# Graph attention and expert layers on eight cores: all dot products on VectorE, node scores on GpSimd, early scale broadcast, split last layer

## The chip, the cores and the metric

The kernel runs on all 8 cores of one Trainium2 chip; each core computes 128 of the 1024 nodes of every batch, and no core waits for another. The metric is the device time of the slowest core in microseconds, the median of several executions. A core has TensorE (matrix products, fp32 sums in PSUM), VectorE, ScalarE, GpSimd, and the queue of SyncE, which here issues every DMA. Each engine works through its own instruction list in order, and only semaphores tie the lists together. So an instruction that waits also holds what stands behind it on its engine.

## The reference

For 8 batches of 1024 nodes with 128 features, a graph-attention block and then a dense mixture of 8 experts, both residual:

```python
x = x + gnn(layernorm(x), adj, W, a)
x = x + ffn(layernorm(x), Wr, br, W1, ..., Wo, bo)
# gnn
h = einsum('bnd,od->bno', x, W)
e = (h @ a_left)[:, :, None] + (h @ a_right)[:, None, :]
e = where(e > 0, e, 0.2 * e); e = where(adj == 0, -1e9, e)
return einsum('bij,bjd->bid', softmax(e), h)
# ffn: three layers per expert e, batch norm and relu after the first two
w = softmax(mean(x, axis=0) @ Wr + br)
y = einsum('bfeh,ehd->bfed', h2, Wo) + bo
return einsum('bfed,fe->bfd', y, w)
```

## The kernel before

Per batch b the right-hand node score is a dot product of every node's features with one vector (wr_b), scaled by the node's inverse deviation. A batch holds 8 tiles of 128 nodes, so that is 8 dots. `batch_stats` (L573) and `batch_variance` (L581) run on VectorE, `rstd` (L349) on GpSimd raises the variance to −1/2, `node_sums` (L586) makes the dots on VectorE. In batches 0 and 1 VectorE makes all eight; in batches 2 to 7 it makes four, while GpSimd's `weighted` (L340) multiplies the other four tiles by wr_b and `node_sums_rest` (L601) on VectorE sums the products. `node_scores` (L626) then gives r_kept, and `scaled` (L356) on GpSimd the normalised nodes xs.

On TensorE `row_scores` (L834 to L837) spreads r_kept over the rows and adds the mask; ScalarE's `rising` (L435) and VectorE's `scores` (L634) make the scores, ScalarE's `exponentials` (L444) the probabilities. TensorE transposes these (L851), ScalarE copies them out (probsT, L419), `attend` (L862) multiplies by xs, `project` (L872) by the weights, and `residual` (L646) adds own, the core's own rows. In step s the loop scores batch s+1, attends with batch s, and prepares batch s+2 on VectorE. Steps 3 and 4 also hold the `output_shifts` products (L978).

From step 7 the expert layers follow: 16 units k (expert k mod 8, half k // 8 of the 1024 tokens). `layer1` (L918 to L920) multiplies in three passes with operands split into a high and a low part of type fp32r: hi·hi, lo·hi, hi·lo. `layer2` (L934) and `layer3` (L939) multiply in plain fp32. The high part of W1 is made by ScalarE (`weights_hi`), the low part by GpSimd (`weights_lo`, L367); `weights_scaled` (L682) on VectorE multiplies W2 by a scale s2 that `second_scales` (L967) on TensorE spread over the rows in step 0. VectorE's `gate` (L696) makes a2_g from layer 2 for layer 3. Layer 3 of unit k stands two ticks behind its layer 2 in the later half.

What sets the order is the order of the calls, written out by hand in the block of each engine. SyncE's list begins small (parameters), x of batch 0 in two halves, adj(0), x(1), adj(1), own, x(2), adj(2), x(3), weights, adj(3). `keep_warm` passes on TensorE are fillers whose result is not used.

## Time and profile before

| | before |
|---|---|
| median of 3 runs (lowest, highest) | 111.26 us (110.56, 111.45) |
| the profiled execution | 111.66 us |
| span of its slowest core, core 7 | 109.9 us |
| spans of the eight cores | 106.4 to 109.9 us |
| busy TensorE, VectorE, ScalarE, GpSimd on core 7 | 93.0, 69.7, 61.7, 50.2 us |
| mean granted clock, core 7 | 0.984 |

Busy times per stretch of core 7, from the same profile:

| stretch, us | TensorE | VectorE | ScalarE | GpSimd | granted clock | GB/s |
|---|---|---|---|---|---|---|
| 0 to 17.5 | 10.01 | 11.30 | 7.15 | 11.04 | 0.94 | 257 |
| 17.5 to 36.8 | 16.32 | 17.53 | 14.42 | 15.92 | 0.96 | 263 |
| 36.8 to 54.4 | 15.73 | 17.12 | 13.67 | 14.38 | 1.00 | 62 |
| 54.4 to 66.7 | 10.92 | 6.80 | 8.99 | 8.17 | 1.00 | 1 |
| 66.7 to 109.9 | 40.05 | 16.91 | 17.46 | 0.71 | 1.00 | 13 |

The profiled execution is one run on the hardware; the span runs from the first to the last instruction of a core, and 1.76 us of its time lie outside. Records of pipelined instructions overlap, so busy times are upper figures. Rows of the chain follow the work that ended last back through what released it.

### The profile page before, as it was taken

To read this page: it belongs to the slowest core of one execution; us is meant where nothing else is said; L and a number is where in the kernel's file an instruction comes from. 1 tells how busy PE (TensorE), PEld (TensorE's weight loads), DVE (VectorE), ACT (ScalarE), POOL (GpSimd) and SP (SyncE) were. 2 spreads that over 40 slices of the span, in tenths; PEclk is the share of its full clock that TensorE was granted. 3 is DMA by queue.
4 is the path that set the end of the run, shared out by engine and by line. 5 is a ranking of instruction groups with operands and counts; after the bars stand their busy time and mean duration, and the time that the engine had idled before them with its cause. 6 is when DMAs were issued, how large, how long until landed. Compare 5 with 4: busy or idle time off the path is not lost.

```text
span 109.9 us, 1696 instructions; the slowest of 8 cores (106.4 to 109.9 us)
## 1 busy us (share of the span) xinstructions
PE 93.0 (85%) x524; PEld 70.6 (64%) x524; DVE 69.7 (63%) x236; ACT 61.7 (56%) x102; POOL 50.2 (46%) x51
## 2 busy tenths in 40 slices
PE   4952279989787779898997999999999999999980
PEld 4842179879676669696866776767555544555460
DVE  0279989896999999999747752343635503163370
ACT  4114652898659498795999645889621032322200
POOL 3719859989459796895944970200000000000000
PEclk9999985999999999999999999999999999999999
DMA  2599999999881480000000000000000000010002
GB/s 76 169 268 353 304 334 365 307 291 343 312 328 37 149 239 3 0 3 3 0 6 0 0 0 0 0 0 0 6 0 0 0 0 0 0 69 27 0 0 95
DMA packets 3320, 11.23 MB, mean 102 GB/s; under 512 B 368, under 2 KB 752, under 8 KB 3184
## 3 DMA queue, kind: packets, MB, share of 16 engines
q1 hardware_dynamic: 3312, 11.13, 31.1%
q8 instruction: 4, 0.07, 0.3%
q14 instruction: 4, 0.03, 0.1%
HBM read 10.61 MB, written 0.52 MB: 101 GB/s over the span
## 4 chain that ended last, share of the span: by engine, by line
PE 63%; DMA 10%; DVE 10%; issue 7%; ACT 3%; POOL 3%; SPq 2%; ACTq 0%; DVEq 0%
PE bank L934 12%; PE bank L939 11%; DMA own<-x_own 10%; PE bank L862 9%; PE bank L834 6%; PE bank L918 3%; PE bank L920 3%; PE bank L919 3%; PE bank L837 2%; PE bank L842 2%; DVE y_out L586 2%; ACT probsT L419 2%; PE bank L851 2%; POOL x_rstd L363 1%; PE bank L978 1%
## 5 line engine op out<-in xcount | busy, mean ns | idle before, releaser
L475 ACT ACTIVATE a<-bank,bn_t,bn_s 128x512 f32<-128x512 f32 x16 | 12.5, 780 | 18.2 <-PE bank L920 18.1
L862 PE MATMUL bank<-probsT,xs 128*128 128x128 f32 x128 | 16.1, 279 | 2.9 <-ACT probsT L419 2.9
L862 PEld LDWEIGHTS bank<-probsT,xs 128*128 128x128 f32 x128 | 15.0, 192 | 4.3 <-issue 4.2
L349 POOL TENSOR_TENSOR n_rstd<-n_var,minus_half 128x8 f32<-128x8 f32 x8 | 13.2, 1644 | 7.5 <-DVE n_var L581 7.4
L696 DVE SCALAR_TENSOR_TENSOR a_g<-bank,neg_t,route_b 128x512 f32<-128x512 f32 x9 | 6.8, 751 | 13.7 <-PE bank L934 10.9
L934 PE MATMUL bank<-a,w_raw 128*128 128x512 f32 x30 | 15.4, 595 | 0.0
L356 POOL TENSOR_TENSOR xs<-x_t,n_rstd 128x1024 f32<-128x1024 f32 x8 | 15.4, 1925 | 0.0
L435 ACT ACTIVATE slope_part<-bank,l_col 128x1024 f32<-128x1024 f32 x8 | 8.9, 1117 | 9.9 <-PE bank L837 9.8
L834 PE MATMUL bank<-ident,r_kept 128*128 128x128 f32 x64 | 9.3, 292 | 5.5 <-DVE r_kept L626 5.1
L939 PE MATMUL bank<-a_g,w_raw 128*128 128x512 f32 x28 | 13.6, 592 | 0.0
L573 DVE BATCH_NORM_STATS2 n_stats<-x_t 128x6 f32<-128x256 f32 x32 | 11.8, 413 | 2.7 <-DMA x_t<-x_pairs 2.5
L834 PEld LDWEIGHTS bank<-ident,r_kept 128*128 128x128 f32 x64 | 7.6, 147 | 6.4 <-DVE r_kept L626 5.8
L586 DVE CUSTOM_DVE_ANT_0 y_out<-x_t,wr_b 128x128 f32<-128x128 f32 x40 | 11.7, 326 | 0.0
L918 PE MATMUL bank<-xT_hi,w_hi 128*128 128x512 f32 x16 | 10.5, 655 | 0.8 <-POOL w_lo L367 0.8
L426 ACT ACTIVATE mask<-adj_t,big 128x1024 bf16<-128x1024 int32 x8 | 9.3, 1160 | 3.0 <-DMA adj_t<-adj 3.0
L634 DVE CUSTOM_DVE_ANT_0 score<-bank,slope_part 128x1024 f32<-128x1024 f32 x8 | 9.7, 1213 | 0.3 <-ACT slope_part L435 0.3
L444 ACT ACTIVATE probs<-score,neg_max 128x1024 f32<-128x1024 f32 x8 | 9.3, 1158 | 1.1 <-DVE neg_max L634 1.1
L340 POOL TENSOR_TENSOR xw<-x_t,wr_b 128x512 f32<-128x512 f32 x6 | 7.8, 1298 | 2.9 <-DMA x_t<-x_pairs 2.9
L419 ACT ACTIVATE probsT<-bank 128x512 f32<-128x512 f32 x16 | 8.6, 596 | 0.0
L851 PE MATMUL bank<-ident,probs 128*128 128x128 f32 x64 | 8.3, 273 | 0.0
L934 PEld LDWEIGHTS bank<-a,w_raw 128*128 128x128 f32 x30 | 5.4, 190 | 4.5 <-issue 3.4
L842 PE MATMUL bank<-ident 128*128 128x128 f32 x36 | 6.8, 362 | 1.6 <-POOL ident L328 1.6
(122 smaller groups left out, 157.9 us busy)
## 6 DMA issues: line engine op xcount, KB each, us to landing
adj_t<-adj SPq DMA_DIRECT2D x8, 512.0 KB, 9.0
x_t<-x_pairs SPq DMA_DIRECT2D x7, 512.0 KB, 9.2
w_raw<-weights SPq DMA_DIRECT2D x1, 1536.0 KB, 16.7
x_t<-x_pairs SPq DMA_DIRECT2D x2, 256.0 KB, 5.1
own<-x_own SPq DMA_DIRECT2D x1, 512.0 KB, 10.8
out_T<-y_out SPq DMA_DIRECT2D x1, 256.0 KB, 2.1
out_T<-y_out SPq DMA_DIRECT2D x2, 128.0 KB, 2.3
small<-smalls SPq DMA_DIRECT2D x1, 117.0 KB, 2.5
```

Of the source, the lines that this page charges most:

```text
L349: tt(n_rstd[:, b % 3], n_var[:, b % 2], minus_half[:, 0:T], ALU.pow).then_inc(n_rstd_ready, 1)
L356: tt(xs[:, b % XS_SLOTS].rearrange("p (t e) d -> p t e d", e=2), pair_view(x_t[:, b % X_SLOTS]), n_rstd[:, b % 3].rearrange("p (t e) -> p ...
L419: return nc.scalar.activation(dst, src, ACT.Copy)
L475: nc.scalar.activation(a1[:, k % A1_SLOTS], bank[:, k % 2], ACT.Relu, bias=bn_t[:, e:e + 1], scale=bn_s[:, e:e + 1]).then_inc(a1_ready, 1)
L573: last = v.bn_stats(n_stats[:, b % 2, t], x_t[:, b % X_SLOTS, t * 2 * D:(t + 1) * 2 * D])
L586: return v.tensor_tensor_reduce(products, pair_view(x_t[:, b % X_SLOTS])[:, t // 2, t % 2], weights, 1.0, 0.0, ALU.mult, ALU.add, out)
L834: mm(rb[:, t * P:(t + 1) * P], r_kept[:, b % 2, t:t + 1].to_broadcast([P, P]), ident[:], start=(t % 4 == 0), stop=False, is_transpose=True)
L851: last = nc.tensor.transpose(bank[:, 2 + h, t * P:(t + 1) * P], probs[:, b % 2, q * P:(q + 1) * P], ident[:])
L862: last = mm(attT_ps, xs[:, b % XS_SLOTS, t], probsT[:, b % 2, t * P:(t + 1) * P], start=(t == 0), stop=(t == T - 1))
L918: mm(bank[:, k % 2], w1_hi[:, cols], xT_hi[:, half(h)], start=True, stop=False)
L934: mm(bank[:, 2 + k % 2], w_raw[:, 1, e * P:(e + 1) * P], a1[:, k % A1_SLOTS], start=True, stop=True).then_inc(z2_ready, 1)
L939: mm(bank[:, 6 + h], w_raw[:, 2, e * P:(e + 1) * P], a2_g[:, k % G_SLOTS], start=False, stop=(k in (E - 1, LAST - 2))).then_inc(y_psum, 1)
```

## The change

All eight dots of every batch are made on VectorE (`node_sums` to T); `weighted`, `node_sums_rest` and the tile xw are gone. From batch 2 on, `node_scores` runs on GpSimd, between `rstd(b)` and `scaled(b-1)`; the factor KEEP moves into wr_b. In the start `scores(0)` stands behind `node_scores(1)`. The load order changes, `second_scales` goes ahead of `row_scores(0)`, and `row_scores` waits for the mask only ahead of its mask products. `weights_hi` is made in two halves, `weights_scaled` goes behind `normalise(2)` and `residual(6)`. Layer 3 of units 6 to 13 is computed like layer 1: W_o and a2_g are split, and three fp32r passes take the place of one fp32 product.

```diff
-DVE_TILES = [8, 8, 4, 4, 4, 4, 4, 4]
+        SPLIT = range(EARLY, LAST - 1)
...
@block.sync
-            sp.dma_start(small[:], smalls).then_inc(small_loaded, 16)
             for i, part in enumerate((x_first_loaded, x_loaded[0])):
...
+                if i == 0:
+                    sp.dma_start(small[:], smalls).then_inc(small_loaded, 16)
+            load_x(1)
             load_adj(0)
-            load_x(1)
             load_adj(1)
+            load_x(2)
             sp.dma_start(own[:], x_own).then_inc(own_loaded, 16)
-            load_x(2)
...
@block.gpsimd
-            def weighted(b):
...
+            def node_scores(b):
+                pool.wait_ge(n_rstd_ready, b + 1)
+                pool.wait_ge(r_raw_ready, b + 1)
+                pool.wait_ge(rb_psum, b - 1)
+                tt(r_kept[:, b % 2], r_raw[:, b % 2], n_rstd[:, b % 3], ALU.mult).then_inc(r_ready, 1)
...
             def weights_lo(part):
-                pool.wait_ge(w_hi_ready, 1)
+                pool.wait_ge(w_hi_ready, part + 1)
...
             rstd(1)
-            weighted(2)
             scaled(0)
             for b in range(2, B + 1):
                 if b < B:
                     rstd(b)
+                    node_scores(b)
                 scaled(b - 1)
-                if b + 1 < B:
-                    weighted(b + 1)
...
             rstd2(3)
+            pool.wait_ge(wo_hi_ready, 1)
+            await_xn2(pool, B - 1)
+            tt(wo_lo[:], w_raw[:, 2], wo_hi[:].bitcast(F32), ALU.subtract).then_inc(wo_lo_ready, 1)
...
@block.scalar
-            copy(wr_b[:], bank[:, 6, 0:D]).then_inc(wr_ready, 1)
+            nc.scalar.activation(wr_b[:], bank[:, 6, 0:D], ACT.Copy, scale=KEEP).then_inc(wr_ready, 1)
...
+            copy_s2(0)
+            copy_s2(1)
             act.wait_ge(consts, 3)
             non_edges(0)
...
+                if s == B - 2:
+                    weights_hi(0)
                 if s + 1 < B:
                     rising(s + 1)
...
                 if s == B - 2:
-                    weights_hi()
+                    weights_hi(1)
...
@block.vector
+            def last_weights_hi():
+                dve.wait_ge(w_loaded, 16)
+                v.tensor_copy(wo_hi[:], w_raw[:, 2]).then_inc(wo_hi_ready, 1)
+            def split(k):
+                dve.wait_ge(gate_ready, k + 1)
+                if k >= EARLY + 2:
+                    dve.wait_ge(y_psum, k - 1)
+                v.tensor_copy(a2_hi[:, k % 2], a2_g[:, k % G_SLOTS]).then_inc(g_hi_ready, 1)
+                dve.wait_ge(g_hi_ready, k - EARLY + 1)
+                v.tensor_tensor(a2_lo[:, k % 2], a2_g[:, k % G_SLOTS], a2_hi[:, k % 2].bitcast(F32), ALU.subtract).then_inc(g_lo_ready, 1)
...
+            batch_stats(0, range(TP // 2))
             dve.wait_ge(small_loaded, 16)
...
-            batch_stats(0)
+            batch_stats(0, range(TP // 2, TP))
...
-            node_sums(1, range(1, DVE_TILES[1]))
-            scores(0)
+            node_sums(1, range(1, T))
             own_sum(1)
-            node_sums_rest(1)
             own_score(1)
             node_scores(1)
+            scores(0)
...
                 if s == B - 1:
-                    weights_scaled()
                     normalise(2)
                 residual(s - 1)
+                if s == B - 1:
+                    weights_scaled()
                 if s + 2 < B:
-                    node_sums(s + 2, range(3, DVE_TILES[s + 2]))
+                    node_sums(s + 2, range(3, T))
...
             tokens_lo(2)
+            last_weights_hi()
             residual(B - 1)
...
                 gate(k)
+                if k in SPLIT:
+                    split(k)
...
@block.tensor
             def layer3(k):
...
+                pe.wait_ge(wo_lo_ready, 1)
+                pe.wait_ge(g_hi_ready, k - EARLY + 1)
+                mm(bank[:, 6 + h], wo_hi[:, cols], a2_hi[:, k % 2], start=False, stop=False)
+                mm(bank[:, 6 + h], wo_lo[:, cols], a2_hi[:, k % 2], start=False, stop=False)
+                pe.wait_ge(g_lo_ready, k - EARLY + 1)
+                mm(bank[:, 6 + h], wo_hi[:, cols], a2_lo[:, k % 2], start=False, stop=(k in (E - 1, LAST - 2))).then_inc(y_psum, 1)
...
             keep_warm(6)
+            second_scales()
+            keep_warm(4)
             row_scores(0)
             pe.wait_ge(own_loaded, 16)
+            pe.wait_ge(s2_b_ready, 2)
...
                 transpose_probs(s)
-                if s == 0:
-                    second_scales()
```

In the queue of SyncE the first loads stood like this before:

```order
L296 DMA small<-smalls 128x234
L300 DMA x_t<-x_pairs 128x512 x2
L294 DMA adj_t<-adj 128x1024
L288 DMA x_t<-x_pairs 128x1024
L294 DMA adj_t<-adj 128x1024
L305 DMA own<-x_own 128x1024
L288 DMA x_t<-x_pairs 128x1024
L294 DMA adj_t<-adj 128x1024
```

and stand like this now (x_t of 128x512 is a half of batch 0, of 128x1024 a whole batch):

```order
L301 DMA x_t<-x_pairs 128x512
L304 DMA small<-smalls 128x234
L301 DMA x_t<-x_pairs 128x512
L291 DMA x_t<-x_pairs 128x1024
L297 DMA adj_t<-adj 128x1024 x2
L291 DMA x_t<-x_pairs 128x1024
L309 DMA own<-x_own 128x1024
L297 DMA adj_t<-adj 128x1024
```

x(1) moved ahead of adj(0), x(2) ahead of own, and small behind the first half of x(0).

On GpSimd one turn of the loop, with the part of the next, was before:

```order
L349 TENSOR_TENSOR n_rstd<-n_var,minus_half 128x8
L356 TENSOR_TENSOR xs<-x_t,n_rstd 128x1024
L340 TENSOR_TENSOR xw<-x_t,wr_b 128x512
L349 TENSOR_TENSOR n_rstd<-n_var,minus_half 128x8
L356 TENSOR_TENSOR xs<-x_t,n_rstd 128x1024
```

and is now:

```order
L340 TENSOR_TENSOR n_rstd<-n_var,minus_half 128x8
L347 TENSOR_TENSOR r_kept<-r_raw,n_rstd 128x8
L354 TENSOR_TENSOR xs<-x_t,n_rstd 128x1024
L340 TENSOR_TENSOR n_rstd<-n_var,minus_half 128x8
L347 TENSOR_TENSOR r_kept<-r_raw,n_rstd 128x8
```

xw is gone, and xs of batch b−1 stands behind r_kept of batch b, which waits for the last dot of that batch.

On TensorE one tick of the expert layers in the later half was before (layer 1, layer 3, layer 2):

```order
L918 MATMUL bank<-xT_hi,w_hi 128x512
L919 MATMUL bank<-xT_hi,w_lo 128x512
L920 MATMUL bank<-xT_lo,w_hi 128x512
L939 MATMUL bank<-a_g,w_raw 128x512
L934 MATMUL bank<-a,w_raw 128x512
```

and is now:

```order
L917 MATMUL bank<-xT_hi,w_hi 128x512
L918 MATMUL bank<-xT_hi,w_lo 128x512
L919 MATMUL bank<-xT_lo,w_hi 128x512
L944 MATMUL bank<-a_hi,wo_hi 128x512
L945 MATMUL bank<-a_hi,wo_lo 128x512
L947 MATMUL bank<-a_lo,wo_hi 128x512
L933 MATMUL bank<-a,w_raw 128x512
```

Three passes stand where one product stood, in the same place of the tick.

## Rows read from the trace of the kernel before

**Rows 1.** Chain of work that ended last, core 7, start: start us, us, what.
```profile
3.51 10.84 DMA own<-x_own
...
15.16 2.59 PE bank L842 x14
...
17.75 1.50 PE bank L834 x8
```

**Rows 2.** The page's GB/s moved, in 40 equal slices of 2.75 us.
```profile
GB/s 76 169 268 353 304 334 365 307 291 343 312 328 37 149 239 3 0 3 3 0 6 0 0 0 0 0 0 0 6 0 0 0 0 0 0 69 27 0 0 95
```

**Rows 3.** Timelines of TensorE, core 1 then core 3: start us, us, instruction.
```profile
13.55 0.77 PE L995 MATMUL bank<-ident,own 128*128 128x128 f32 x5 [1.68 <-DMA own<-x_own]
...
14.15 1.73 PE L842 MATMUL bank<-ident 128*128 128x128 f32 x14
...
13.85 1.33 PE L995 MATMUL bank<-ident,own 128*128 128x128 f32 x5 [0.85 <-DMA own<-x_own]
...
18.43 1.46 PE L834 MATMUL bank<-ident,r_kept 128*128 128x128 f32 x8 [0.27 <-DVE r_kept L626]
```

**Rows 4.** The same chain, core 7, one step of the loop.
```profile
35.80 0.98 DVE r_kept L626
...
36.82 1.09 PE bank L834 x8
...
40.12 2.02 PE bank L862 x16
...
42.26 0.79 PE bank L978 x8
```

**Rows 5.** Timeline of core 7, GpSimd (POOL) beside VectorE (DVE).
```profile
35.45 1.29 POOL L340 TENSOR_TENSOR xw<-x_t,wr_b 128x512 f32<-128x512 f32 x1
...
35.72 1.05 DVE L626 SCALAR_TENSOR_TENSOR r_kept<-r_raw,n_rstd 128x8 f32<-128x8 f32 x1
...
39.72 1.91 POOL L356 TENSOR_TENSOR xs<-x_t,n_rstd 128x1024 f32<-128x1024 f32 x1
...
39.99 1.21 DVE L634 CUSTOM_DVE_ANT_0 score<-bank,slope_part 128x1024 f32<-128x1024 f32 x1
```

**Rows 6.** The same chain, change of stage.
```profile
56.61 0.89 PE bank L851 x8
...
58.17 0.95 ACT w_hi L419
...
59.20 1.27 POOL w_lo L367
...
62.14 1.32 DVE xn L670
...
64.94 1.78 PE bank L862 x16
```

**Rows 7.** The same chain, expert layers.
```profile
96.30 0.23 PE bank L919
...
96.76 0.86 PE bank L939 x2
```

**Rows 8.** Timeline of core 7, GpSimd, start.
```profile
12.71 1.69 POOL L349 TENSOR_TENSOR n_rstd<-n_var,minus_half 128x8 f32<-128x8 f32 x1
```

**Rows 9.** Groups of the page: line, operation, count, busy us and mean ns.
```profile
L573 DVE BATCH_NORM_STATS2 n_stats<-x_t 128x6 f32<-128x256 f32 x32 | 11.8, 413 | 2.7 <-DMA x_t<-x_pairs 2.5
...
L586 DVE CUSTOM_DVE_ANT_0 y_out<-x_t,wr_b 128x128 f32<-128x128 f32 x40 | 11.7, 326 | 0.0
...
L626 DVE SCALAR_TENSOR_TENSOR r_kept<-r_raw,n_rstd 128x8 f32<-128x8 f32 x8 | 4.8, 605 | 0.1
...
L601 DVE TENSOR_REDUCE r_raw<-xw 128x4 f32<-128x512 f32 x6 | 4.0, 674 | 0.0
```

**Rows 10.** Timeline of core 7, ScalarE, change of stage.
```profile
60.41 0.29 ACT L419 ACTIVATE attT<-bank 128x128 f32<-128x128 f32 x1
```

**Rows 11.** Groups by line and shape, VectorE, expert layers.
```profile
L696 DVE SCALAR_TENSOR_TENSOR a_g<-bank,neg_t,route_b 128x512 f32<-128x512 f32 x9 | 6.8, 751 | 13.7 <-PE bank L934 10.9 <-PE bank L939 1.7 <-issue 1.1
...
L725 DVE TENSOR_TENSOR y_out<-bank,yc_T 128x512 f32<-128x512 f32 x2 | 1.4, 686 | 0.1
```

More of the change, by code:

```diff
@@ L78, in gat_moe @@
         w1_lo = sb("w1_lo", [P, E * P], F32R)
+        wo_hi = sb("wo_hi", [P, E * P], F32R)
+        wo_lo = sb("wo_lo", [P, E * P], F32R)
         s2_b = sb("s2_b", [P, E * P])
@@ L230, in gat_moe @@
         gate_ready = sem("gate_ready")
+        g_hi_ready = sem("g_hi_ready")
+        g_lo_ready = sem("g_lo_ready")
+        wo_hi_ready = sem("wo_hi_ready")
+        wo_lo_ready = sem("wo_lo_ready")
         y_psum = sem("y_psum")
@@ L380, in _ @@
             rstd(0)
-            pool.wait_ge(wr_ready, 1)
-            weighted(1)
             tt(bn_s[:, 0:E], bn_t[:, 0:E], minus_half[:, 0:E], ALU.pow).then_inc(bn_step, 1)
@@ L482, in relu2, with weights_hi @@
                 nc.scalar.activation(a2[:, k], bank[:, 2 + k % 2], ACT.Relu, bias=bn_t[:, E + e:E + e + 1]).then_inc(a2_ready, 1)
-            def weights_hi():
+            def weights_hi(part):
                 act.wait_ge(w_loaded, 16)
-                copy(w1_hi[:], w_raw[:, 0]).then_inc(w_hi_ready, 1)
+                copy(w1_hi[:, half(part)], w_raw[:, 0, half(part)]).then_inc(w_hi_ready, 1)
             def copy_s2(h):
@@ L594, in node_sums @@
                     last.then_inc(r_raw_ready, 1)
-            def node_sums_rest(b):
-                if DVE_TILES[b] == T:
-                    return
-                dve.wait_ge(xw_ready, sum(n < T for n in DVE_TILES[:b + 1]))
-                v.tensor_reduce(r_raw[:, b % 2, DVE_TILES[b]:], xw[:, b % 2, 0:(T - DVE_TILES[b]) * D].rearrange("p (t d) -> p t d", d=D), AX_X,
-                                ALU.add).then_inc(r_raw_ready, 1)
             def own_sum(b):
@@ L623, in node_scores @@
                 dve.wait_ge(r_raw_ready, b + 1)
-                if b >= 2:
-                    dve.wait_ge(rb_psum, b - 1)
-                v.scalar_tensor_tensor(r_kept[:, b % 2], r_raw[:, b % 2], KEEP, n_rstd[:, b % 3], ALU.mult,
-                                       ALU.mult).then_inc(r_ready, 1)
+                v.tensor_tensor(r_kept[:, b % 2], r_raw[:, b % 2], n_rstd[:, b % 3], ALU.mult).then_inc(r_ready, 1)
             def scores(b):
@@ L756, in _ @@
             batch_variance(2)
-            node_sums(2, range(1, DVE_TILES[2]))
+            node_sums(2, range(1, T))
             own_sum(2)
-            node_sums_rest(2)
             for s in range(1, B):
@@ L769, in _ @@
                     own_score(s + 1)
-                    node_scores(s + 1)
                 if s in (5, 7):
@@ L835, in row_scores @@
                        stop=False, is_transpose=True)
+                if b == 0:
+                    pe.wait_ge(neg_ident_ready, 1)
+                pe.wait_ge(mask_ready, b + 1)
                 for h in range(2):
@@ L937, in layer3 @@
                 e, h = unit(k)
-                pe.wait_ge(gate_ready, k + 1)
-                mm(bank[:, 6 + h], w_raw[:, 2, e * P:(e + 1) * P], a2_g[:, k % G_SLOTS], start=False,
-                   stop=(k in (E - 1, LAST - 2))).then_inc(y_psum, 1)
+                cols = slice(e * P, (e + 1) * P)
+                if k not in SPLIT:
+                    pe.wait_ge(gate_ready, k + 1)
+                    mm(bank[:, 6 + h], w_raw[:, 2, cols], a2_g[:, k % G_SLOTS], start=False, stop=False).then_inc(y_psum, 1)
+                    return
+                pe.wait_ge(wo_lo_ready, 1)
[4 more added lines that the diff above has]
+                mm(bank[:, 6 + h], wo_hi[:, cols], a2_lo[:, k % 2], start=False, stop=(k in (E - 1, LAST - 2))).then_inc(y_psum, 1)
             def last_layer2():
```

27 lines of the change are left out of this document (4 added, 23 removed).

## The prediction

> **What bounds the kernel now.** I read the chain of work that ended last, in order of time, and then the timelines of the engines at the places where that chain changes hands. Core 7 is the slowest core, so its rows carry the sum. The chain falls into four stretches, and the reader should see a different limit in each.
>
> *Start (to 17.75 us).* The chain hangs on one load: own lands 10.84 us after it was handed to its queue, at 14.35. TensorE, which works in program order, then does five transposes and 14 filler passes (keep_warm) before the row scores of batch 1 begin at 17.75 [rows 1]. By then the DMA queue is full: the loads run at 304 to 365 GB/s in the slices from 11 to 19 us [rows 2]. How long TensorE takes from own to the row scores differs by core. The five transposes take 0.77 us on core 1 and 1.33 us on core 3 [rows 3]: the granted clock is at its full level, 2.4 GHz, in the first and at 1.2 GHz in the second, after a pause in which TensorE had nothing to do but wait for own.
>
> *The loop (17.75 to 54 us).* Step s scores batch s+1 and attends with batch s. In the step from 36.82 the chain runs row scores, slope_part and the copy of probsT on ScalarE, attention at 40.12 for 2.02 us, and at 42.26 the shift products, so the next row scores could start at 43.05 [rows 4]. Just before, however, the row scores wait for VectorE: r_kept takes 0.98 us on the chain at 35.80 [rows 4], though it is a 128x8 operation. The timeline shows why: GpSimd's weighted product xw started at 35.45 for 1.29 us, and r_kept, which reads two SBUF tensors, ended just as xw did. The score pass at 39.99, which reads PSUM and one SBUF tensor, keeps its 1.21 us beside GpSimd's xs [rows 5]. So VectorE stalls on GpSimd for two-SBUF-input work only.
>
> *The change of stage (57.5 to 66.7 us).* The chain goes w_hi 0.95, w_lo 1.27, x_rstd, xn 1.32, and the attention of batch 7 runs only from 64.94 [rows 6], because tokens(2) stands ahead of it on TensorE and waits for xn.
>
> *The expert layers (from 66.7 us).* TensorE is back to back. A layer-1 pass takes 0.23 us and a unit has three of them; an fp32 layer-3 product takes 0.86 us [rows 7].
>
> **The change, part by part.** The sum is made against the profiled execution, 111.66 us (its span is 109.9); the median of the runs shown is 111.26, 0.4 lower.
>
> *Load order.* x(2) now stands ahead of own. One load of 512 KB at the mean of the three GB/s entries around it (about 334) [rows 2] is 0.524 MB / 334 GB/s = 1.6 us, so own lands at about 15.9 on core 7. x(1) comes 1.6 us sooner, but that does not release the row scores. From own to the row scores it is 2.3 us at the full clock (core 1: the fillers end at 14.15 + 1.73, the transposes began at 13.55) and 4.6 us at half (core 3: 18.43 − 13.85) [rows 3]; core 7 needed 3.4 (17.75 − 14.35) [rows 1]. TensorE is idle longer than before, so the half clock is the nearer row for the slowest core; I take 4.0. Row scores of batch 1: 15.9 + 4.0 = 19.9, against 17.75: **+2.2 us**, bounds 0.5 (full clock) and 2.8 (half).
>
> *node_scores(1) ahead of scores(0).* GpSimd goes straight from n_rstd(1) to xs, so r_kept of batch 1, which reads two SBUF tensors, can be held for all of xs (1.91 us) as r_kept is held by xw in [rows 5]. n_rstd(1) ends at 12.71 + 1.69 = 14.4 [rows 8]; r_kept then ends at 16.3 and scores(0), 1.21 us, at 17.6. That is under 19.9, so it costs nothing; with the clock up and an early load it would be the limit, which is why the lower bound above is not below zero.
>
> *Dot products.* Six batches get four more dots each and lose the reduction: 4 x 0.326 = 1.30 us more per step, 0.674 less, and r_kept (mean 0.605) goes to GpSimd [rows 9]. VectorE's work per step is unchanged to 0.02 us by these rows. One score pass, four statistics and eight dots are 1.21 + 4 x 0.41 + 8 x 0.33 = 5.5 us by rows whose records overlap in time, so this is the most they take. What goes is the stall: r_kept is now ready before the score pass of the step, and xw is gone. xs stays, but it is queued behind r_kept(b), hence behind the last dot of batch b, and falls on the score pass and the statistics, which do not stall [rows 5]. GpSimd loses 6 products and gains 6 tiny ones. What ends last next is the ring on TensorE and ScalarE: 42.26 − 36.82 = 5.44 us per step without the shift products, 6.2 with them [rows 4]. From the row scores of batch 1 to those of batch 4 there are three steps, 36.82 − 17.75 = 19.07 us now [rows 1, 4]; at 5.44 each they take 16.3, and I add 0.5 for the own_rows products and the first half-clock passes: **−2.3 us**, bounds −1.5 and −2.8. The steps to batches 5 and 6 carry the shift products and already run at the ring's length, so nothing is gained there; nor in the last one.
>
> *Early scale broadcast.* second_scales leaves step 0 and goes ahead of row_scores(0), where TensorE had only fillers and a wait. In step 0 it stood beside the probsT copies. 0, and it makes the pause before own no shorter.
>
> *w_hi in halves, weights_scaled after the residual.* w_lo(0) and x_rstd(2) no longer wait for the end of w_hi at 59.1 [rows 6]. ScalarE's total is the same, so exp(7) and attT, 60.41 to 60.70 [rows 10], stay, and that now ends last. Allowing 0.25 for the layer-1 unit ahead, project (two passes, 0.22), eight transposes (0.89) [rows 6], three layer-1 passes (0.70), two more transposes (0.22) and three passes (0.70) put the attention of batch 7 at 63.7, against 64.94: **−1.2 us**. Bounds: −0.3 if the second w_lo (1.27) holds xn as the first holds it now, −1.6 if attT comes half a microsecond sooner.
>
> *Layer 3 in split precision.* Eight units (6 to 13) trade a 0.86 us product for three passes of 0.23 [rows 7]: 8 x (0.86 − 0.70) = **−1.3 us**. VectorE pays a gate (0.751), a copy and a subtraction of 128x512 per unit. The nearest row for both is the 128x512 output add, 0.686 [rows 11], so at most 2.12 us per unit, under the 2.26 us that TensorE needs (3 x 0.23 + 3 x 0.23 + 0.86); a third layer stands 2.9 us behind its second, so latency is covered. The Trainium skill ("VectorE: DVE Perf Modes", the perf-mode tier table) lists fp32 copies at about half the time of two-input operations; as an estimate from that page the copy would be nearer 0.35, and the sum the same. Without cover (VectorE pacing) this term is 0.
>
> Sum: 2.2 − 2.3 − 1.2 − 1.3 = −2.6; 111.66 − 2.6 = 109.1, and less the 0.4 between this execution and the median, **108.7 us**.
>
> **Rivals.**
> *A. The start costs less.* The clock stays up while TensorE waits for own, as on core 1 [rows 3]; then +0.5 instead of +2.2: 107.0 us. Against it: one slow core of eight is enough to lose it, and the pause grows. Chance 0.18.
> *B. The start is not won back.* Half clock (+2.8), a loop that gives back 2.0, the lower bound of the change of stage (−0.3) and the full tail (−1.3): −0.8, so 111.26 − 0.8 = 110.5 us, within 1%. For it: own is on the chain already. Against it: the ring rows leave no other limit in the loop. Chance 0.14.
> *C. Slower: the dots collide with xs.* If r_kept on GpSimd came late, xs (1.9 us) would fall on the next batch's dots in each of the six steps. A stall is as long as what is left of xs, so at most 1.9 us; at half of that, as r_kept shows under xw [rows 5], 1.0 us, VectorE's step goes from 5.5 to 6.5 against the ring's 5.44 to 6.2, about +0.7, six times, +4.2: 108.7 + 4.2 = 112.9 us. It decides from the point at which xs ends after the first dot, which stands 1.21 + 4 x 0.41 = 2.8 us behind the last dot of the batch before [rows 5, 9]; xs, behind a small product that I take at 0.2, ends 2.1 behind it. The Trainium skill ("SBUF — State Buffer", SBUF: two separate sides) says that VectorE work with two SBUF inputs and GpSimd work that reads SBUF lock each other out for the whole instruction; the trace agrees, since r_kept ended with xw after 1.05 us. Chance 0.05.
> *D. The split does not pay.* VectorE paces the expert layers or the waits between passes leave gaps; the tail stays as it is: 108.7 + 1.3 = 110.0 us. Against it: 2.12 is under 2.26. Chance 0.05.
>
> **How the numbers follow.** The forecast has 0.58, A 0.18, B 0.14, D 0.05, C 0.05. The range from 106.9 to 110.3 takes in A, the forecast with its bounds and D, and leaves out most of B and all of C, about 2 in 10. About 1% is what a measurement of this kernel can tell from no change: 110.15 to 112.37. Faster: the forecast, A and half of D and of the edge of B, 0.80. Within 1%: most of B and the rest of D, 0.15. Slower: C, 0.05.
>
> **What would show it.** In the changed kernel's profile: own landing near 15.9 and the row scores of batch 1 near 19 to 20 on the slow cores; steps of about 5.4 us without and 6.2 with shift products; no r_kept on VectorE after batch 1, and dots of about 0.3 us with none near 1.8; the attention of batch 7 not waiting for xn; layer-3 units of 0.7 us, and expert layers 1.3 us shorter from the first layer-2 product to the end. The prediction is wrong if row scores still wait for r_kept in the loop, if VectorE's gates end a TensorE wait in the tail, or if own's landing does not move.

## The result and the profile after

| | before | after |
|---|---|---|
| median of the runs side by side (lowest, highest) | 111.36 us (110.56, 112.85) | 108.03 us (106.24, 109.22) |
| ratio, with its 95% interval | | 0.960 (0.947 to 0.973) |
| the profiled execution | 111.66 us | 107.05 us |
| span of its slowest core, core 7 | 109.9 us | 105.3 us |
| spans of the eight cores | 106.4 to 109.9 us | 102.9 to 105.3 us |

The forecast was 108.7 us. The ratio leaves out two disturbed executions of the changed kernel, 109.01 and 109.22, so that two are left, 106.24 and 107.05; 0.960 of 111.36 is 106.9 us. The forecast had the direction and the stages, and was too cautious by 0.7 us against the median, by 1.8 against the ratio. The page of the changed kernel, core 7: busy time and share, the granted clock and the GB/s in slices of 2.63 us (the GB/s answer to [rows 2]).

```profile
PE 92.3 (88%) x540; PEld 73.9 (70%) x540; DVE 73.3 (70%) x289; ACT 61.5 (58%) x103; POOL 46.6 (44%) x52
...
PEclk9999997599999999999999999999999999999999
...
GB/s 25 220 255 338 274 342 372 302 290 364 321 140 204 195 174 237 0 0 0 3 0 6 0 0 0 0 0 0 0 0 6 0 0 3 0 0 100 0 0 100
```

VectorE is busy 3.6 us longer in a shorter span, TensorE's share rises from 85% to 88%, and the clock still dips once, at the start. The chain of work that ended last, core 7 (start us, us, what), at the places of [rows 1, 4, 6, 7]:

```profile
4.34 11.51 DMA own<-x_own
...
16.65 2.42 PE bank L842 x14
19.07 1.67 PE bank L831 x8
...
35.62 0.87 PE bank L831 x8
...
61.90 1.78 PE bank L862 x16
63.69 0.86 PE bank L933 x2
...
95.32 0.23 PE bank L944
...
102.08 0.79 DVE y_out L719 x2
```

own lands at 4.34 + 11.51 = 15.85 us. There is no r_kept on the chain any more, nor w_lo, nor VectorE's xn of [rows 6]; an earlier xn, ScalarE's, is on it with 0.72 us from 52.10. From the marks of the two profiles, stretch by stretch on core 7 (starts of row scores by TensorE's timeline, which stand up to 0.2 us ahead of the chain's):

| stretch | before, us | after, us | difference | predicted |
|---|---|---|---|---|
| to the row scores of batch 1 | 17.54 | 18.86 | +1.3 | +2.2 |
| to those of batch 4 (three steps) | 19.28 | 16.60 | −2.7 | −2.3 |
| to those of batch 7 (three steps) | 17.56 | 17.24 | −0.3 | 0 |
| to the attention of batch 7 | 10.56 | 9.20 | −1.4 | −1.2 |
| from the first layer-2 product to the last output add | 39.69 | 38.39 | −1.3 | −1.3 |
| rest (the last store) | | | −0.3 | 0 |
| sum | | | −4.6 (of the span) | −2.6 |

The two terms of the later stages came out to 0.2 us. The start cost 0.9 us less than its term, and the loop gave 0.7 more than its own, counting the steps to which the prediction gave nothing.

What became of VectorE and GpSimd in the loop, core 7's timeline (start us, us, instruction), against [rows 5]:

```profile
27.93 1.21 DVE L621 CUSTOM_DVE_ANT_0 score<-bank,slope_part 128x1024 f32<-128x1024 f32 x1
...
28.14 0.20 POOL L347 TENSOR_TENSOR r_kept<-r_raw,n_rstd 128x8 f32<-128x8 f32 x1 [1.05 <-issue]
...
28.30 1.91 POOL L354 TENSOR_TENSOR xs<-x_t,n_rstd 128x1024 f32<-128x1024 f32 x1
...
30.77 0.27 DVE L584 CUSTOM_DVE_ANT_0 y_out<-x_t,wr_b 128x128 f32<-128x128 f32 x1
```

xs ends at 30.21, ahead of the first dot; it falls on the score pass and the statistics, which keep their lengths. The node scores take 0.20 us on GpSimd and are ready at 28.34, where the row scores that need them start at 30.23.

The groups of the page and of the groups by shape (count, busy us, mean ns of one, idle before them) that answer to [rows 9, 11]:

```profile
L584 DVE CUSTOM_DVE_ANT_0 y_out<-x_t,wr_b 128x128 f32<-128x128 f32 x64 | 15.0, 283 | 0.3 <-ACT wr_b L490 0.3
...
L571 DVE BATCH_NORM_STATS2 n_stats<-x_t 128x6 f32<-128x256 f32 x32 | 11.7, 413 | 4.9 <-DMA x_t<-x_pairs 4.9
...
L683 DVE SCALAR_TENSOR_TENSOR a_g<-bank,neg_t,route_b 128x512 f32<-128x512 f32 x9 | 6.7, 749 | 2.6 <-PE bank L933 1.9 <-PE bank L940 0.5
L698 DVE TENSOR_TENSOR a_lo<-a_g,a_hi 128x512 fp32r<-128x512 f32 x8 | 5.5, 693 | 0.3
...
L696 DVE CAST a_hi<-a_g 128x512 fp32r<-128x512 f32 x8 | 3.4, 427 | 0.9 <-PE bank L947 0.7
```

A dot takes 283 ns on the mean where it took 326: the longest of the 64 takes 306, while one of the 40 before took 1845. The split costs VectorE 0.75 + 0.43 + 0.69 = 1.87 us per unit, under the 2.12 allowed and under TensorE's 2.24 (the prediction wrote 2.26, but its terms add up to 2.24, and that is what a unit takes on the chain). The Trainium skill ("VectorE: DVE Perf Modes", the perf-mode tier table), by which the copy was estimated at 0.35, had its direction right: 0.43 against 0.69 for the subtraction of the same shape.

### The profile page after: what moved, and what is told of

The parts are those of the page before. It is cut to its first block, busy times and chain, and to the rows that moved or that the text cites. A ratio compares the mean times of both kernels' runs of the same rounds, so it can differ in the third digit from the quotient of the medians.

```text
span 105.3 us, 1794 instructions; the slowest of 8 cores (102.9 to 105.3 us)
## 1 busy us (share of the span) xinstructions
PE 92.3 (88%) x540; PEld 73.9 (70%) x540; DVE 73.3 (70%) x289; ACT 61.5 (58%) x103; POOL 46.6 (44%) x52
## 4 chain that ended last, share of the span: by engine, by line
PE 68%; DMA 11%; issue 8%; ACT 6%; SPq 3%; DVE 1%; ACTq 0%; DVEq 0%
PE bank L862 13%; PE bank L933 12%; DMA own<-x_own 11%; PE bank L831 6%; PE bank L940 5%; PE bank L917 4%; PE bank L919 4%; ACT probsT L416 4%; PE bank L918 4%; PE bank L837 3%; PE bank L842 2%; PE bank L947 2%; PE bank L944 2%; PE bank L945 2%; ACT slope_part L432 2%
## 5 line engine op out<-in xcount | busy, mean ns | idle before, releaser
L472 ACT ACTIVATE a<-bank,bn_t,bn_s 128x512 f32<-128x512 f32 x16 | 12.4, 777 | 16.6 <-PE bank L919 16.6
L584 DVE CUSTOM_DVE_ANT_0 y_out<-x_t,wr_b 128x128 f32<-128x128 f32 x64 | 15.0, 283 | 0.3 <-ACT wr_b L490 0.3
L917 PE MATMUL bank<-xT_hi,w_hi 128*128 128x512 f32 x16 | 10.5, 656 | 0.0
L842 PE MATMUL bank<-ident 128*128 128x128 f32 x44 | 8.8, 376 | 1.6 <-POOL ident L331 1.6
L842 PEld LDWEIGHTS bank<-ident 128*128 128x128 f32 x44 | 8.2, 283 | 1.6 <-POOL ident L331 1.6
L831 PEld LDWEIGHTS bank<-ident,r_kept 128*128 128x128 f32 x64 | 8.1, 152 | 0.0
L633 DVE SCALAR_TENSOR_TENSOR x<-bank,row_rcp,own 128x128 f32<-128x128 f32 x8 | 2.8, 350 | 7.3 <-PE bank L872 6.5
L683 DVE SCALAR_TENSOR_TENSOR a_g<-a,neg_t,route_b 128x512 f32<-128x512 f32 x6 | 4.3, 750 | 4.9 <-PE bank L940 2.6
## 6 DMA issues: line engine op xcount, KB each, us to landing
w_raw<-weights SPq DMA_DIRECT2D x1, 1536.0 KB, 17.5
```

Of the source, the lines that this page charges most:

```text
L472: nc.scalar.activation(a1[:, k % A1_SLOTS], bank[:, k % 2], ACT.Relu, bias=bn_t[:, e:e + 1], scale=bn_s[:, e:e + 1]).then_inc(a1_ready, 1)
L584: return v.tensor_tensor_reduce(products, pair_view(x_t[:, b % X_SLOTS])[:, t // 2, t % 2], weights, 1.0, 0.0, ALU.mult, ALU.add, out)
L831: mm(rb[:, t * P:(t + 1) * P], r_kept[:, b % 2, t:t + 1].to_broadcast([P, P]), ident[:], start=(t % 4 == 0), stop=False, is_transpose=True)
L842: mm(bank[:, 5, 0:P], ident[:], ident[:], start=True, stop=True)
L917: mm(bank[:, k % 2], w1_hi[:, cols], xT_hi[:, half(h)], start=True, stop=False)
```

## The experiments

Each kernel is the changed one with one thing undone or moved, or the kernel before with one thing of the change. Beside the time I read the starts of the row scores on TensorE, batch by batch, on the cores whose granted clock stayed at its full level (2.4 GHz), since a core that falls to half (1.2 GHz) at the start blurs the first step. On such cores the changed kernel takes 15.75 us from the row scores of batch 1 to those of batch 4, and 17.25 from there to batch 7. In the kernel before, core 1 takes 17.12 and 17.55; it is the quickest there, as cores 6 and 2, also at the full clock, take 17.69 and 19.14 for the first three steps. The mean of all eight cores is 18.0 us before and 16.0 after.

**The dots, back to half of them.** Is it the headline of the change, all dots on VectorE, that won the loop? The product goes back behind xs on GpSimd, the reduction to VectorE.

```
+                if b + 1 < B:
+                    weighted(b + 1)
...
-                    node_sums(s + 2, range(3, T))
+                    node_sums(s + 2, range(3, DVE_TILES[s + 2]))
...
+                if s + 2 < B:
+                    node_sums_rest(s + 2)
```

> The changed kernel with GpSimd's weighted product xw and VectorE's reduction back for batches 2 to 7 (four dots each instead of eight); r_kept stays on GpSimd and the load order stays as changed. Tells apart which half of the loop's edit won. Theory (the move of r_kept won, the product alone costs little): xw stands behind r_kept and xs on GpSimd, from 2.1 to 3.4 us after the last sum, and reaches the dots, which begin 2.8 us after it; one dot of each batch is stalled by about 0.5 us, and the three steps from the row scores of batch 1 to those of batch 4 take 15.75 to 17.0 us on a core with the clock at its full level (15.75 in the changed kernel); time 107 to 108.3. Rival (the dots on VectorE won): the steps go back to the 17.1 us that core 1 of the kernel before shows, or above, and the time to 108.4 or more.

Measured: 107.20 us, ratio 0.960 (0.954 to 0.967), the ratio of the changed kernel itself; 15.75 and 17.25 us on core 1. Timeline of its core 1:

```profile
30.86 0.20 POOL L366 TENSOR_TENSOR r_kept<-r_raw,n_rstd 128x8 f32<-128x8 f32 x1 [0.28 <-POOL n_rstd L359]
31.02 1.92 POOL L373 TENSOR_TENSOR xs<-x_t,n_rstd 128x1024 f32<-128x1024 f32 x1
...
32.67 1.04 PE L864 MATMUL bank<-ident,r_kept 128*128 128x128 f32 x8
32.88 1.31 POOL L350 TENSOR_TENSOR xw<-x_t,wr_b 128x512 f32<-128x512 f32 x1
33.40 0.94 DVE L606 CUSTOM_DVE_ANT_0 y_out<-x_t,wr_b 128x128 f32<-128x128 f32 x1
```

The product does hold a dot, for 0.94 us instead of 0.28. But the node scores r_kept are ready at 31.06 and the row scores start at 32.67: 1.6 us of slack takes such a stall up. Taking the product out and making all eight dots on VectorE is worth nothing here, in these steps.

**The node scores back on VectorE**, the dots left as changed: off GpSimd's list and onto VectorE's.

```
                     rstd(b)
-                    node_scores(b)
...
                     own_score(s + 1)
+                    node_scores(s + 1)
```

> The changed kernel with the node scores r_kept of batches 2 to 7 back on VectorE, ahead of each step's statistics; all eight dots stay on VectorE and the weighted product stays out. GpSimd's xs then follows the inverse deviation directly and falls on the dots, which read two SBUF tensors. Theory (VectorE stalls for the whole of xs): each step gains up to 1.9 us of stalled dots, one dot of each batch shows near 2 us instead of 0.28, VectorE's step becomes 7 us or more against the ring's 5.4 to 6.2, and the row scores of batch 4 come 2 to 5 us later than in the changed kernel (16.55 us behind those of batch 1); time 110 to 114. Rival (only the weighted product was in the way, and xs has room): the steps stay at 5.4 us without shift products and the time within 0.5 us of 107.

Measured: 113.9 to 118.5 us in four executions. On core 1, whose clock is 1.000, the steps take 19.36 and 19.60 us, +3.6 and +2.35, and its span goes from 103.6 to 109.9. Core 1's timeline:

```profile
33.50 1.90 POOL L354 TENSOR_TENSOR xs<-x_t,n_rstd 128x1024 f32<-128x1024 f32 x1
...
33.57 1.99 DVE L583 CUSTOM_DVE_ANT_0 y_out<-x_t,wr_b 128x128 f32<-128x128 f32 x1
...
37.72 0.16 DVE L615 TENSOR_TENSOR r_kept<-r_raw,n_rstd 128x8 f32<-128x8 f32 x1
...
37.93 1.09 PE L833 MATMUL bank<-ident,r_kept 128*128 128x128 f32 x8 [1.88 <-DVE r_kept L615]
```

r_kept itself takes 0.16 us, yet the row scores wait 1.88 us for it: xs no longer queues behind the last dot and falls on the next batch's, one of which takes 1.99 us. This is rival C's mechanism, and its price per step was too small: over the six steps core 1 loses 6.0 us, 1.0 per step and 2.1 in the dearest (7.32 where it was 5.22), where 0.7 was worked out. On three other cores two dots of batch 7 are held one after the other, and that step takes 9.0 to 9.3 us. The Trainium skill ("SBUF — State Buffer", SBUF: two separate sides) says that VectorE work with two SBUF inputs and GpSimd work that reads SBUF exclude each other for whole instructions; the trace agrees, 1.99 us of dot beside 1.90 us of xs, and 1.21 us for the score pass beside xs, as without it.

**Only the node scores moved, in the kernel before**, onto GpSimd's list ahead of xs.

```
                     rstd(b)
+                    node_scores(b)
                 scaled(b - 1)
...
                     own_score(s + 1)
-                    node_scores(s + 1)
```

> The kernel before with one thing of the change alone: r_kept of batches 2 to 7 on GpSimd, between the inverse deviation and xs (its constant factor folded into the dot weights). The weighted product, the reduction, the load order, the scales in step 0, the whole w_hi and the fp32 layer 3 stay. Theory (this move, not the dots, is what the loop's edit won): on a core at the full clock the three steps from the row scores of batch 1 to those of batch 4 take about 16.4 us (17.1 on core 1 of the kernel before, 16.4 with the scales back in step 0), the three to batch 7 take 17.25 (17.55 before), and the time falls by about 1.0 us: 110.3, a ratio of 0.991. Rival (the dots on VectorE are needed as well, as part of the stall goes with xw): the steps stay within 0.2 us of 17.1 and 17.55 and the time within 0.4 us of before.

Measured: 110.47 us, ratio 0.989 (0.985 to 0.994), so −1.2 us; 16.38 to 16.80 us on the eight cores, where they were 17.12 to 19.28, and 17.25. The rival falls: this one small instruction, on another engine's queue, carries all of the later steps' 0.3 us and most of the earlier steps' gain. The mean of the eight cores falls from 18.0 to 16.5 us, 1.5 of the 2.0 us that the whole change gives; against core 1 alone it is about half.

**The scales back in step 0.** The rest turned up in the run from which I expected nothing.

```
-            keep_warm(6)
-            second_scales()
-            keep_warm(4)
+            keep_warm(14)
...
                 transpose_probs(s)
+                if s == 0:
+                    second_scales()
...
                 copy_pT(s, 1)
+                if s == 0:
+                    copy_s2(0)
+                    copy_s2(1)
```

> The changed kernel with the broadcast of the second scales back in step 0, behind the transposes of the probabilities, and 14 filler passes where it stood. Theory (it had no part in the time, before or after): row scores of batches 1, 2 and 4 where they are in the changed kernel, within 0.3 us from the same start; time 106 to 108. Rival (it shortens step 0): the step from the row scores of batch 1 to those of batch 2, 5.1 us at the full clock, grows by the broadcast's products, 0.5 us or more.

Measured: 108.44 us, ratio 0.970 (0.964 to 0.976). The rival is right, one step later than it said: from the row scores of batch 2 to those of batch 3 every core takes 6.05 us instead of 5.42, and those at the full clock 16.40 to batch 4 instead of 15.75. The chain of its core 5 shows where:

```profile
19.78 0.65 ACT probsT L416 x2
...
20.63 1.10 ACT s_b L416 x2
21.73 0.78 ACT mask L423
...
22.62 1.26 ACT probs L441 x2
```

The two copies of the spread scales stand on ScalarE between the copies of probsT and the exponentials of batch 1, and ScalarE is part of the ring. The products on TensorE were free, as the prediction had it: the step in which they stand, to the row scores of batch 2, takes 5.11 to 5.14 us at the full clock, with them and without. The copies were not free. So 15.75 becomes 16.40, near the 16.38 to 16.80 of the kernel with only r_kept moved: the two moves together account for these three steps.

**The scales early, alone, in the kernel before** (the same move the other way; its diff is that part of the change).

> The kernel before with the early broadcast of the second scales alone: its products ahead of the row scores of batch 0 with fillers behind them, its two copies ahead of the first non-edges on ScalarE. Theory from the run with the scales back in step 0 (there the two copies, 1.1 us on ScalarE, stood on the chain ahead of the exponentials of batch 1 and cost 0.64 us): the three steps to batch 4 get up to 0.65 us shorter, 16.5 to 16.9 on a core at full clock, and the time up to 0.65 lower: 110.6 to 111.3. Rival (in the kernel before r_kept on VectorE is what the row scores wait for, so the copies are covered): the steps and the time stay within 0.2 us, as the prediction had it.

Measured: 111.48 us, ratio 0.995 (0.990 to 1.000): at most a small gain, at the edge of the noise. On three cores the three steps take 16.6 us, on the others 17.2 to 18.2, and on all eight the row scores of batch 4 still wait 0.40 to 0.70 us for r_kept. TensorE's row scores of batch 4, its core 0:

```profile
35.63 1.09 PE L833 MATMUL bank<-ident,r_kept 128*128 128x128 f32 x8 [0.56 <-DVE r_kept L625]
```

Both expectations hold in part: with r_kept still on VectorE the wait behind it takes back some of what the copies give.

**Layer 3 in fp32 again.**

```
-        SPLIT = range(EARLY, LAST - 1)
+        SPLIT = range(0)
...
-            last_weights_hi()
```

> The changed kernel with every layer-3 product of units 6 to 13 in fp32 again, and without the copies and subtractions that split its operands. Theory (TensorE bounds the tail): eight products go back from three passes of 0.23 to one of 0.86, 8 x (0.86 - 0.69) = 1.3 to 1.4 us more from the first layer-2 product to the end (38.30 us in the changed kernel, so 39.6), time 108.4. Rival (VectorE's two extra operations per unit took back a part, or the wait between the passes did): the stretch grows by 0.7 or less. Nothing ahead of 63.7 us should move in either case.

Measured: 109.33 us, ratio 0.976 (0.969 to 0.983). Its chain, core 7:

```profile
62.34 1.78 PE bank L858 x16
64.12 0.86 PE bank L929 x2
...
103.81 0.79 DVE y_out L716 x2
```

From 64.12 to 103.81 are 39.69 us, against 38.39 with the split: +1.30, as from the attention of batch 7 backwards nothing changes. VectorE's copies cost the tail nothing; the rival falls. The time is 0.9 us above the one expected, but not by this stretch: the attention of batch 7 stands 9.20 us behind its row scores, as in the changed kernel.

**w_hi in one piece again.**

```
-                copy(w1_hi[:, half(part)], w_raw[:, 0, half(part)]).then_inc(w_hi_ready, 1)
+                copy(w1_hi[:], w_raw[:, 0]).then_inc(w_hi_ready, 1)
...
-                if s == B - 2:
-                    weights_hi(0)
...
-                    weights_hi(1)
+                    weights_hi(0)
```

> The changed kernel with w_hi copied in one piece again, at the place where it stood before, behind the non-edges of ScalarE's step 6; weights_scaled stays where the change put it. Theory (w_hi, w_lo and x_rstd in a row held xn): the attention of batch 7 comes 0.9 to 1.3 us later than in the changed kernel, counted from the row scores of batch 7 (9.20 us there, 10.5 in the kernel before), time 108.0 to 108.4. Rival (the gain of this stretch came from weights_scaled, which now stands behind the residual on VectorE): the stretch stays within 0.3 us of 9.2.

Measured: 108.50 us, ratio 0.967 (0.958 to 0.976). Its chain, core 4:

```profile
57.26 0.96 ACT w_hi L416
...
58.29 1.28 POOL w_lo L365
...
63.35 1.78 PE bank L860 x16
```

The row scores of batch 7 start at 53.34 there, so the stretch takes 10.01 us, against 9.20 and 10.56: the halves are worth 0.8 of the 1.36 us. What gives the other 0.55 was not tried by itself, but the traces point to weights_scaled. In the kernel before, core 7, it stands on VectorE beside GpSimd's x_rstd, and xn waits for that; below them the x_rstd of this run, core 4:

```profile
59.77 1.78 DVE L682 TENSOR_TENSOR w_raw<-w_raw,s_b 128x1024 f32<-128x1024 f32 x1
...
60.43 1.68 POOL L363 TENSOR_TENSOR x_rstd<-x_var,minus_half 128x2 f32<-128x2 f32 x1
...
62.14 1.72 DVE L670 TENSOR_SCALAR xn<-x,x_stats,x_rstd 128x128 f32<-128x128 f32 x2 [0.59 <-POOL x_rstd L363]
...
59.52 0.70 POOL L361 TENSOR_TENSOR x_rstd<-x_var,minus_half 128x2 f32<-128x2 f32 x1
```

x_rstd takes 1.67 to 1.69 us on all eight cores before, and 0.69 to 0.71 here and in the changed kernel, where weights_scaled stands behind the residual and TensorE no longer waits for xn. The other moves leave this stretch as it was: with the product back, the scales back, own first or no split, TensorE's timeline has 9.0 to 9.1 us for it, as in the changed kernel, and with only r_kept or only the scales moved 10.4 to 10.5, as before.

**own ahead of x(2) again.** Now the start.

```
-            load_x(2)
             sp.dma_start(own[:], x_own).then_inc(own_loaded, 16)
+            load_x(2)
```

> The changed kernel with one line moved back: own is loaded ahead of x(2). Theory (own's landing sets the row scores of batch 1): own lands near 14.3 us instead of 15.85 on the slowest core; what ends last ahead of the row scores is then the first score pass, which ended at 17.1 in the changed kernel, so they begin at 17.1 to 17.8 instead of 19.07, and the whole is 1.3 to 2.0 us shorter than the changed kernel (107.05 profiled): 105.0 to 105.8. Rival (x(2) is what the loop needs): the row scores of batch 1 come earlier, but those of batch 4 stay at 35.6, since VectorE gets x(2) 1.6 us later, and the time stays at 107.

Measured: 106.52 us, ratio 0.952 (0.945 to 0.958). The row scores of batch 1 begin at 16.69 to 17.98 us on all cores, much as expected, but the span falls less: on five cores the steps to batch 4 now take 16.15 to 17.57 us. Chain of its slowest core, core 1:

```profile
15.53 13.49 DMA x_t<-x_pairs
29.04 0.07 DVE n_stats L571
```

This load is x(4), issued when the slot of batch 0 comes free and queued behind 1.5 MB of weights; VectorE waits 2.4 us for it. Both theories have a part: own's place costs the start, and behind it stands the load queue, though it is x(4) that is late and not x(2).

**own first, and the weights later.**

```
-            sp.dma_start(w_raw[:].rearrange("p w n -> p (w n)"), weights.rearrange("p w e n -> p (w e n)")).then_inc(w_loaded, 16)
...
                 load_adj(b)
+                if b == 5:
+                    sp.dma_start(w_raw[:].rearrange("p w n -> p (w n)"), weights.rearrange("p w e n -> p (w e n)")).then_inc(w_loaded, 16)
```

> The changed kernel with own ahead of x(2), and with the 1.5 MB of expert weights loaded behind x(5) and the mask of batch 5 instead of ahead of the mask of batch 3. Theory (with own first, x(4) sets the row scores of batch 4 on the slowest cores: on core 1 it was issued at 15.53, landed 13.49 us later behind the weights, and VectorE waited for it to 29.04): x(4) comes about 1.5 MB / 330 GB/s = 4.6 us sooner, no VectorE wait for a load of x stands in the loop, all cores take 15.8 us from the row scores of batch 1 to those of batch 4, the spread between the cores shrinks to that of their starts (1.3 us), and the slowest core is 0.8 to 1.8 us shorter than with own first alone (104.5): time 104.5 to 105.7. Rival 1 (VectorE's late start, by x(2), is what holds it, not the queue behind the weights): row scores of batch 4 stay at 34 and above on several cores, time 106.3. Rival 2 (the weights now come late): TensorE's shift products of step 4 or ScalarE's w_hi wait for them, and the time rises above 107.

Measured: 105.72 us, ratio 0.947 (0.943 to 0.952). All cores but one take 15.77 or 15.78 us (the other 16.32), spans are 102.5 to 103.5, and nothing waits for the weights.

**The fillers ahead of the wait for own.** How much of the start is the clock?

```
             row_scores(0)
 
+            keep_warm(7)
             pe.wait_ge(own_loaded, 16)
...
             last.then_inc(ownT_psum, 1)
-            keep_warm(7)
```

> The changed kernel with the 14 filler passes that stand between own's transposes and the row scores of batch 1 moved ahead of the wait for own, into the pause of up to 2.1 us in which TensorE waited for it. Nothing else moves. Theory (on the slowest cores the start costs more than own's lateness because the granted clock fell to half behind that pause, and because 1.7 to 2.4 us of fillers stand on the chain): own still lands at 15.9, the clock stays at its full level on every core, the transposes take 0.77 us and the row scores of batch 1 begin at 16.7 to 17.5 instead of 18.86 on core 7; time 105.0 to 106.5, with row scores of batch 4 at 34 or later where x(4) is late. Rival (the clock is not the matter; row scores 1 wait for the score pass or for r_kept anyway): they stay at 18 or later on the slow cores and the time at 107.

First what the changed kernel does. TensorE's timeline and the windows (us; busy of TensorE, its weight loads, VectorE, ScalarE, GpSimd with counts; granted clock; DMA share; GB/s), its core 7, then the timeline of core 1:

```profile
15.89 0.77 PE L1005 MATMUL bank<-ident,own 128*128 128x128 f32 x5 [1.89 <-DMA own<-x_own]
16.49 2.58 PE L842 MATMUL bank<-ident 128*128 128x128 f32 x14
...
15.50:16.70 1.20, 0.81 (x7) 0.81 (x8) 1.20 (x2) 0.70 (x2) 0.44 (x1) 1.00 1.14 379
16.70:17.50 0.80, 0.80 (x8) 0.80 (x7) 0.80 (x4) 0.80 (x3) 0.00 (x0) 0.79 0.85 271
17.50:18.30 0.80, 0.80 (x6) 0.80 (x5) 0.80 (x3) 0.80 (x1) 0.00 (x0) 0.50 1.25 430
...
15.93 0.77 PE L1005 MATMUL bank<-ident,own 128*128 128x128 f32 x5 [0.70 <-DMA own<-x_own]
16.54 1.73 PE L842 MATMUL bank<-ident 128*128 128x128 f32 x14
```

After a pause of 1.89 us core 7 still runs the transposes at the full clock; it falls to half only under the fillers, which take 2.58 us instead of 1.73. In slices of 0.2 us the clock is 1.00 up to 17.0, 0.89 in the next and 0.50 from 17.2, about 1.3 us after the transposes began, and it is back at 1.00 from 20.6; so the row scores of batch 1 run at half as well, 1.88 us instead of 1.04. After a pause of 0.70 us, on core 1, it does not fall. Of the eight cores of this profile the three with pauses of 1.89 to 2.46 us fall and the five with 0.70 to 1.18 do not. But the length of this pause alone does not decide: core 2 of the kernel before paused for 2.12 us and kept 1.00. With the fillers in the pause:

```profile
14.54 1.72 PE L842 MATMUL bank<-ident 128*128 128x128 f32 x14
16.64 0.77 PE L1006 MATMUL bank<-ident,own 128*128 128x128 f32 x5 [0.38 <-DMA own<-x_own]
17.48 1.06 PE L831 MATMUL bank<-ident,r_kept 128*128 128x128 f32 x8
```

Measured: 106.59 us, ratio 0.955 (0.949 to 0.960). The mean clock is 0.996 or more on every core of the profiled execution (core 7 shows 0.984 in one of the three others), and core 7's row scores of batch 1 begin at 17.48 though own lands 0.75 us later than before the move. On the other cores they begin at 16.90 to 17.92, on six of them behind the first score pass, so the rival has a part as well. The theory holds for the start of core 7, and the time is 0.1 above its range, because here too some cores wait for x(4): 17.64 us for the three steps on core 7.

**Fillers ahead and weights later.**

> The changed kernel with the fillers ahead of the wait for own and the expert weights loaded behind x(5). Theory: as with the fillers ahead alone, and no core's VectorE waits for x(4), so all cores take 15.75 us from the row scores of batch 1 to those of batch 4; every span within 1.2 us of the others, time 104.6 to 105.4, no slower than the run with own first and the weights late (105.72) or the one with the late transposes (105.43), which pay 0.3 us in step 0. Rival (the starts, not the steps, set the spread): the same 105.4 to 105.8 as those.

Measured: 105.88 us, ratio 0.949 (0.945 to 0.953): the rival. No core takes more than 16.25 us for the three steps, but own's transposes began at 15.0 to 17.5 us, and the latest core sets the end.

**own's transposes later still.** Behind the transposes of step 0, with the first score pass ahead of the small node-score work, 18 filler passes instead of 14 where they stood, and the weights later:

```
                 transpose_probs(s)
+                if s == 0:
+                    own_transposes()
...
+            scores(0)
             own_score(1)
             node_scores(1)
-            scores(0)
```

> The changed kernel with own still behind x(2), but its five transposes moved behind the transposes of the probabilities of step 0, the first score pass ahead of own_score(1) and node_scores(1) on VectorE, and the weights loaded behind x(5). Theory (TensorE waits for own only because the transposes stand where they do): the row scores of batch 1 wait for r_kept of batch 1 or the first score pass instead and begin at 16 to 17.2 us on all cores; the steps take 15.8 us to batch 4, so the time is 104.0 to 105.5. Rival (the pause only moves): the transposes, later in step 0, make the copies of the probabilities and the attention of batch 0 wait, and the step from batch 1 to batch 2 takes 6 us or more instead of 5.1; then the time is 105.5 to 106.5.

Measured: 105.43 us, ratio 0.945 (0.940 to 0.950). Row scores of batch 1 at 16.7 to 17.7 us, now behind VectorE's r_kept, and 16.12 us to batch 4 on every core: the copies of own's transposes stand in step 0 where the scales' copies stood and cost 0.32 us, from batch 2 to batch 3. This version, and the two others with the weights later, beat the kernel before by 5%. They also lie below the changed kernel, 0.945 to 0.949 against 0.960, though its interval (0.947 to 0.973, from two executions) meets theirs; 105.43 to 105.88 us are too close to rank them.

## Why the prediction was right, and which steps were not

**Start (+2.2, measured +1.3).** Half right. own landed at 15.85 where 15.9 was worked out from the GB/s row. The step that was mis-sized is "I take 4.0" from own to the row scores: it was set between the rows at the full and at the half clock and measured 3.2 (19.07 − 15.85), because the clock stayed up for about 1.3 us after own came, so that ahead of the row scores only fillers ran slow. The reason given, that a longer pause brings the half clock, did not follow from its rows: in [rows 3] the core with the longer pause, 1.68 us, ran the transposes at the full clock and the one with 0.85 us at half. The trace has core 3 at 0.50 from 9 us on, ahead of that pause, and its 4.6 us include 0.27 us of waiting for r_kept. Rival A's time, 107.0, is nearest to the 106.9 of the ratio, but not by its mechanism, as the slow cores did fall to half.

**Loop (−2.3, measured −2.7; later steps 0, measured −0.3).** By the chain's marks, from which the term was worked out, 19.07 became 16.55, −2.5. The sign and the place were right. Three steps of the argument were not, so that the sum comes so near is in part luck:
- The gain was put on the stall that goes with xw. The run with the product back shows that xw may stay, behind xs; what counts is that r_kept leaves VectorE's queue and that xs stands behind it. The prediction did say that xs, queued behind r_kept, misses the dots, and the run with the scores on VectorE shows that this was the step on which all hung.
- "Early scale broadcast: 0" was wrong: 0.65 us. It costed the eight products on TensorE and left out the two copies that follow on ScalarE, which the ring goes through.
- The ring's length was read from steps whose row scores had just waited. [rows 4] have them at 1.09 us on the chain; when r_kept is ready early they take 0.87, and the same step 5.22 instead of 5.44. The same holds for the steps to batches 5 and 6, "already at the ring's length": 6.13 became 6.05, and the last 5.29 became 5.15.

**Change of stage (−1.2, measured −1.4).** Right in size. The halves of w_hi, to which the whole term was given, are worth 0.8 us; the other 0.55 goes with x_rstd, which weights_scaled held for about 1.0 us, a step that the prediction did not have. That this is weights_scaled is read from the traces and was not tried by itself.

**Layer 3 (−1.3, measured −1.3).** Right, in the profile and when undone.

**The sum.** −2.6 against −4.6: 0.9 from the start, 0.7 from the loop, and about 0.4 from the last store and the change of stage. All errors had one sign: the 4.0 us had been chosen on the cautious side, and the scales, the shorter ring and x_rstd were not seen. That the median came within 0.7 us is luck; the parts as measured give 107.05, at the lower edge of the stated range.

**The rivals.** B did not come, as the loop gave back more than the start took. C did not come, and its mechanism exists. D is refuted by the run without the split.

## What to carry to other kernels

A transfer of work between engines is priced by what stands behind it in each queue: here one 128x8 multiplication mattered because it held the 1.9 us operation behind it away from VectorE's dots, while four large dots more or less mattered nothing. Follow every edit to the last instruction that it issues on any engine of the ring: the products were free, their copies were not. And when a wait is removed, look for the next one in the load queue, where 1.5 MB that nobody needs yet can stand ahead of 0.5 MB that the loop waits for.

## What the runs showed of the hardware

- The granted clock did not fall during TensorE's pause but after it: on core 7 the transposes at 15.89 ran at full speed, and about 1.3 us later the clock went to 0.5 and stayed there to about 20.4 us. A pause of 0.70 us on core 1 had no such effect, and one of 2.12 us on core 2 of the kernel before had none either; what decides is open. With fillers in the pause all cores of the profiled execution had a mean of 0.996 or more.
- A dot beside GpSimd's xs lasted as long as xs (1.99 us beside 1.90), while an element-wise pass of PSUM and SBUF kept its 1.21 us. The other way round, GpSimd's x_rstd took 1.68 us beside VectorE's weights_scaled, which reads two SBUF tensors, and 0.70 without it.
- The same eight transposed passes take 1.09 us on the chain when they start out of a wait for r_kept, and 0.87 when TensorE comes straight from the attention before (0.93 behind the shift products).
